# Bias rows of two projections summed by TensorE, and VectorE's first tasks in another order

## The chip, the cores and the metric

The kernel runs on the 8 cores of one Trainium2 chip. Each core computes one sequence (4096 rows of 1024 features) of a batch of 8, with the same program and the same weights. The cores exchange nothing. The metric is the device time in microseconds (us) of the slowest core; less is better.

Each core has TensorE (PE: matmuls, from SBUF into PSUM), VectorE (DVE), ScalarE (ACT), GpSimd (POOL), and SyncE (SP), which here only issues DMAs. Each engine has a queue of its own and works it off in order; semaphores are all that ties the engines together. What the prediction speaks of is which engine waits for which at the start of the program.

## What is computed

Only the parts of the reference that the first phase of the kernel touches are kept here. `x` is normalised twice (`_layernorm`, then again with `ln1_g` and `ln1_b`), giving `h`.

```python
h = _layernorm(x, ln1_g, ln1_b)
v = h @ Wv + bv
log_f = jax.nn.log_sigmoid(h @ Wf + bf)
log_i = jax.nn.log_sigmoid(h @ Wi + bi)
o = jax.nn.sigmoid(h @ Wo + bo)
...
attn = scores @ v          # causal, with decays from log_f and log_i
x = x + o * attn
...
W1 = _compose_weight(fc1_logits, fc1_A, fc1_B)   # top 32 of 256 low-rank weights
W2 = _compose_weight(fc2_logits, fc2_A, fc2_B)
```

The kernel folds the gain `ln1_g` into the weights (Wv scaled row by row) and the shift `ln1_b` into the bias: with `b1 = ln1_b`, the bias row of the first projection is `b1 @ Wv + bv`, and that of the second is `b1 @ Wo + bo`. These are **the two bias rows**, 1024 numbers each, needed in all 128 partitions, since they are added to every row of `v` and `o`. After the attention comes a feed-forward block (W1, W2 with 3072 hidden features), then a second one (4096 hidden features) whose weights are composed on the chip from gathered low-rank parts. Neither is touched by the change.

## The kernel before, in words

All work is in tiles of 128 rows of `x`, numbered t = 0 to 31. The phases are: the **start** (weights and the first six tiles are loaded and prepared), the **loop** over k = 0 to 31 (one tile of attention in each round), the rest of the composition of the first composed weight, the first feed-forward block, the second composition, and the second feed-forward block. The change touches the start alone.

In the start, Wv arrives in 8 chunks of 128 rows (512 KB each, f32, 128 partitions x 1024), called v0 to v7, in the 8 staging buffers `stg`; Wo arrives in 8 more, o0 to o7, in the same buffers. Chunk u has a use on two engines:

- ScalarE scales it by `ln1_g` and casts it to bf16 (`scale_w`, one instruction, semaphore `s_wsc`);
- VectorE adds it, times the column of `b1` that belongs to it, to an accumulator `accv` or `acco` (`chunk`, semaphore `s_wac`). The first chunk also gets `bv` or `bo` added into partition 0.

SP may load an o chunk into a buffer only when both are done with the v chunk in it (`s_wsc` and `s_wac`). When the eight are summed, TensorE multiplies the accumulator by a matrix of ones (`bias_row`, two f32 matmuls into PSUM `psC`), which sums over the partitions and spreads the result over all of them, and VectorE copies psC to `bvp` or `bop`.

For each of the tiles x0 to x5, the start has a chain over four engines: `stats(t)` on VectorE (mean and variance) -> `rstd(t)` on POOL -> `rows_of_h(t)` on ScalarE (two instructions: `hrow`, the normalised row in bf16, and `xs`) -> `to_cols(t)` on TensorE (8 transposes) -> `take_cols(t)` on ScalarE (copy to `hT`). Besides these the start has the top-k selection (`topk_rank`, `topk_weight`, `topk_slot`, `topk_place` on VectorE, with three tiny matmuls on TensorE between them; it ends in `idxu`, `s_idx`, which the gathers of POOL need), the projections of tile 0 (`proj_v(0)`, 16 matmuls; `evac_v(0)` on VectorE; `proj_o(0)`), and the gates of tiles 0 to 3 (`gate_z`, `gate_cols`, `gate_bc` on TensorE; `gates1` to `gates4` on VectorE and ScalarE).

The order of all this is written by hand. The list `START` gives the order of loads for SP, of work for ScalarE, and, before the change, of work for VectorE too; `TAKE` says after which entry ScalarE takes the columns of a tile. TensorE has its own written order.

The loop begins on TensorE when `bop` has been copied out of psC (`s_bp` 2): `gate_den(0)`, then `num(0)`, the first matmul of round 0. In round 0, VectorE does `stats(6)`; POOL's `rstd(6)` waits for it, and behind that, in POOL's queue, stand the four gathers `gather_b(0, ...)` into `blk`. The first `compose` on TensorE, which stands in round 2, waits for these gathers and for `resw`, which ScalarE makes in rounds 0 and 1 (`scale_a`). Ahead of `rstd(6)` POOL has `gather_a(2)` and `gather_a(3)`, which wait for `s_wsc` 16 and `s_wac` 16, since they write into the last staging buffers.

Of the kernel before, what the change touches and what calls it, by code (L numbers as in the profile page):

```python
# [50 lines left out]
def build_program():  # L51
# [221 lines left out]
    with nc.Block() as block:  # L273
# [291 lines left out]
        def _(e):  # L565
# [136 lines left out]
            gate_bc(0, 1)
            e.wait_ge(s_wac, 16)
            e.wait_ge(s_bp, 1)
            bias_row(acco)
# [117 lines left out]
        def _(v):  # L823
# [20 lines left out]
            def chunk(u):  # L844
                a, c = (accv, acco)[u // 8], u % 8
                v.wait_ge(s_stg[u % 8], 16 * (u // 8 + 1))
                if c == 0:
                    v.tensor_scalar(a, stg[u % 8], cst[:, C_B1:C_B1 + 1], None, op0=ALU.mult).then_inc(s_wac, 1)
                    v.wait_ge(s_rows, 16)
                    v.wait_ge(s_wac, u + 1)  # L850
                    r = u // 8 * D
                    v.tensor_tensor(a[0:1, :], a[0:1, :], rows[0:1, r:r + D], op=ALU.add).then_inc(*dv.up())
                    v.wait_ge(*dv.now())
                else:
                    v.wait_ge(s_wac, u)
                    v.scalar_tensor_tensor(a, stg[u % 8], cst[:, C_B1 + c:C_B1 + c + 1], a,
                                           op0=ALU.mult, op1=ALU.add).then_inc(s_wac, 1)
# [528 lines left out]
```

## Time and profile before

| | |
|---|---|
| Median of 3 runs | 2405.53 us (2405.48 to 2406.17) |
| Profiled execution, its time | 2406.65 us |
| Its span (first to last instruction of the slowest core, core 5) | 2405.1 us |
| Spans of the 8 cores | 2393.9 to 2405.1 us |
| TensorE busy on core 5 | 2302.3 us (96%) |
| VectorE, ScalarE, POOL busy | 957.3, 742.3, 376.6 us |
| First matmul of the loop (`num(0)`) on core 5 | 85.66 us |
| First `compose` on core 5 | 115.19 us |

A busy share is an average over very different phases. TensorE is nearly always busy after the loop has begun, and mostly idle before. So the table says little about the start, and the start is read from the timelines of single engines between 0 and 90 us. In a timeline a row is a run of like instructions; `[9.22 <-PE psB L685]` means that the engine had been idle for 9.22 us, and that the wait ended when the instruction of line 685 on TensorE was done.

### The profile page before, as it was taken

What the parts mean: (1) busy time and instruction counts of PE and PEld (TensorE: products, weight loads), DVE (VectorE), ACT (ScalarE), POOL (GpSimd) and SP (SyncE); (2) the same over time, 40 slices, a digit from 0 to 9 for tenths busy, and PEclk for the clock granted to TensorE, in tenths of its full rate; (3) what the DMA queues carried; (4) which work ended last, traced back from release to release, by engine and by line L of the source; (5) the groups of instructions that cost most, each with busy time, mean ns of one, the idle gap of its engine ahead of it and who ended that gap; (6) DMA issues with size and microseconds to landing.
All of it is one profiled execution on the core that took longest, in us unless ns stands there. A gap on an engine that the chain in (4) does not pass through costs nothing.

```text
span 2405.1 us, 31250 instructions; the slowest of 8 cores (2393.9 to 2405.1 us)
## 1 busy us (share of the span) xinstructions
PE 2302.3 (96%) x11028; PEld 1052.2 (44%) x11028; DVE 957.3 (40%) x1601; ACT 742.3 (31%) x1020; POOL 376.6 (16%) x462
## 2 busy tenths in 40 slices
PE   2699999999999999999999999999999999999998
PEld 1244444444444444444444444444444444444443
DVE  5576666654766876786763000010101010010101
ACT  4553444421432443343253111303121221213030
POOL 1222222201232232233233110000000000000000
PEclk9799999999999999999999999999999999999999
DMA  7559667668744344344358665021102111111101
GB/s 230 132 176 169 142 147 153 135 149 213 229 147 117 110 140 136 106 122 142 94 149 239 118 122 105 18 70 36 71 18 71 36 53 52 36 53 36 53 18 53
DMA packets 134121, 264.36 MB, mean 110 GB/s; under 512 B 74321, under 2 KB 74449, under 8 KB 130513
## 3 DMA queue, kind: packets, MB, share of 16 engines
q1 hardware_dynamic: 117074, 191.06, 25.9%
q0 software_dynamic: 12288, 62.92, 14.9%
q10 hardware_dynamic: 4608, 8.39, 0.9%
q8 instruction: 92, 1.51, 0.3%
q14 instruction: 59, 0.48, 0.1%
HBM read 224.59 MB, written 79.69 MB: 127 GB/s over the span
## 4 chain that ended last, share of the span: by engine, by line
PE 86%; DVE 4%; issue 3%; ACT 3%; DMA 2%; POOL 1%; DVEq 0%; SPq 0%; ACTq 0%; POOLq 0%
PE psC L796 9%; PE psA L816 9%; PE psB L816 9%; PE psD L656 7%; PE psC L743 6%; PE psB L757 6%; PE psA L757 6%; PE psD L796 5%; PE psE L796 5%; PE psC L780 4%; PE psB L569 3%; PE psA L569 3%; PE psD L743 3%; PE psE L743 3%; PE psE L780 2%
## 5 line engine op out<-in xcount | busy, mean ns | idle before, releaser
L825 DVE BATCH_NORM_STATS2 st<-psA 128x6 f32<-128x512 f32 x16 | 11.2, 699 | 774.5 <-PE psA L816 774.5
L796 PE MATMUL psC<-xnT,w1c_b 128*128 128x512 bf16 x1024 | 231.5, 379 | 1.2 <-ACT w2c_b L1299 1.2
L816 PE MATMUL psA<-w2c_b,gT 128*128 128x512 bf16 x1024 | 223.6, 379 | 0.0
L438 POOL TENSOR_TENSOR mva<-mva,powc 128x1 f32<-128x1 f32 x64 | 48.8, 763 | 1115.3 <-DVE mva L842 1103.1
L816 PE MATMUL psB<-w2c_b,gT 128*128 128x512 bf16 x960 | 209.6, 379 | 0.0
L656 PE MATMUL psD<-blk,resw 128*128 128x512 bf16 x864 | 198.2, 383 | 7.2 <-DMA blk<-b1t,idxu 4.0
L743 PE MATMUL psC<-h2T,w1a_b 128*128 128x512 bf16 x768 | 173.6, 379 | 1.7 <-ACT wst L1197 1.3
L757 PE MATMUL psA<-w2a_b,mT 128*128 128x512 bf16 x768 | 168.4, 379 | 0.0
L757 PE MATMUL psB<-w2a_b,mT 128*128 128x512 bf16 x768 | 168.4, 379 | 0.0
L796 PEld LDWEIGHTS psC<-xnT,w1c_b 128*128 128x128 bf16 x1024 | 100.2, 98 | 122.2 <-issue 1.7
L816 PEld LDWEIGHTS psA<-w2c_b,gT 128*128 128x128 bf16 x1024 | 100.0, 98 | 121.0
L1104 DVE SCALAR_TENSOR_TENSOR prel<-prel 128x512 f32<-128x512 f32 x192 | 136.6, 725 | 32.5 <-ACT prel L1276 32.5
L816 PEld LDWEIGHTS psB<-w2c_b,gT 128*128 128x128 bf16 x960 | 94.1, 98 | 113.1
L1316 ACT ACTIVATE gT<-psC 128x512 bf16<-128x512 f32 x128 | 76.3, 597 | 211.5 <-PE psC L796 211.5
L656 PEld LDWEIGHTS psD<-blk,resw 128*128 128x128 bf16 x864 | 84.2, 98 | 108.4 <-issue 12.7
L569 PE MATMUL psA<-wv_b,hT 128*128 128x512 bf16 x512 | 120.9, 391 | 5.2 <-ACT wv_b L1162 5.2
L796 PE MATMUL psE<-xnT,w1c_b 128*128 128x512 bf16 x512 | 121.0, 379 | 0.0
L796 PE MATMUL psD<-xnT,w1c_b 128*128 128x512 bf16 x512 | 121.0, 379 | 0.0
L569 PE MATMUL psB<-wo_b,hT 128*128 128x512 bf16 x512 | 117.6, 383 | 3.4 <-ACT wo_b L1162 3.4
L743 PEld LDWEIGHTS psC<-h2T,w1a_b 128*128 128x128 bf16 x768 | 74.2, 98 | 95.1 <-issue 7.5
L757 PEld LDWEIGHTS psB<-w2a_b,mT 128*128 128x128 bf16 x768 | 75.2, 98 | 90.6
L757 PEld LDWEIGHTS psA<-w2a_b,mT 128*128 128x128 bf16 x768 | 75.1, 98 | 90.7
(181 smaller groups left out, 2888.8 us busy)
## 6 DMA issues: line engine op xcount, KB each, us to landing
xs<-x SPq DMA_DIRECT2D x32, 512.0 KB, 11.0
xb_scr<-xs SPq DMA_DIRECT2D x32, 512.0 KB, 7.5
xa<-xb_scr SPq DMA_DIRECT2D x32, 512.0 KB, 4.2
xr<-xb_scr SPq DMA_DIRECT2D x32, 512.0 KB, 3.6
xo<-x SPq DMA_DIRECT2D x32, 512.0 KB, 4.4
x_scr<-yb SPq DMA_DIRECT2D x32, 512.0 KB, 5.2
x1r<-x_scr SPq DMA_DIRECT2D x32, 512.0 KB, 4.0
out<-fo SPq DMA_DIRECT2D x31, 512.0 KB, 2.9
```

Of the source, the lines that this page charges most:

```text
L438: e.tensor_tensor(m[:, 3:4], m[:, 2:3], powc[:, 0:1], op=ALU.pow).then_inc(*po.up())
L569: mm = e.matmul(ps[:, n * 512:(n + 1) * 512], hT[t % HT][:, c * 128:(c + 1) * 128], w[:, c * 1024 + n * 512:c * 1024 + (n + 1) * 512], sta ...
L656: mm = e.matmul(cbank(j), resw[:, (i // 4) * 8192 + q * 512 + (i % 4) * 128:(i // 4) * 8192 + q * 512 + (i % 4 + 1) * 128], blk[n % 2][:, ...
L743: mm = e.matmul(fcb[j % 4], w1a_b[:, c * HA + fb * 128:c * HA + (fb + 1) * 128], h2T[g % 2][:, c * 512:(c + 1) * 512], start=(c == 0), sto ...
L757: mm = e.matmul(psAB[u % 2][:, n * 512:(n + 1) * 512], mT[:, fb * 512 + i * 128:fb * 512 + (i + 1) * 128], w2a_b[:, fb * 1024 + n * 512:fb ...
L780: mm = e.matmul(fcb[j % 4], blk2[n % 2][:, q * 512 + (fb % 4) * 128:q * 512 + (fb % 4 + 1) * 128], resw2[:, h * 8192 + q * 512:h * 8192 + ...
L796: mm = e.matmul(fcb[j % 4], w1c_b[:, o:o + 128], xnT[g % 2][:, c * 512:(c + 1) * 512], start=(c == 0), stop=(c == 7))
L816: mm = e.matmul(psAB[u % 2][:, n * 512:(n + 1) * 512], gT[:, fb * 512 + i * 128:fb * 512 + (i + 1) * 128], w2c_b[:, fb * 1024 + n * 512:fb ...
L825: v.bn_stats(st[p][:, 0:6], src[:, 0:512]).then_inc(*dv.up())
L1104: v.scalar_tensor_tensor(pr, pr, 0.01, pr, op0=ALU.mult, op1=ALU.max).then_inc(s_lk, 1)
L1316: a.activation(gT[:, fb * 512:(fb + 1) * 512], fcb[i % 4], AF.Gelu_apprx_tanh).then_inc(s_ge, 1)
```

## The change

The accumulators `accv` and `acco`, the VectorE function `chunk` and the TensorE function `bias_row` are gone. TensorE now does the sum itself, chunk by chunk: the stationary operand of a matmul is the column of `b1` for this chunk, repeated 128 times, the moving operand is the raw f32 chunk in its staging buffer, and the 8 chunks accumulate in psC; a ninth pair of matmuls, with one partition, adds `bv` or `bo`. That is 36 f32 matmuls of 512 columns where there were 4. `s_wac` is now raised by TensorE. VectorE's order is written out anew, without the chunks; x1 and x2 come earlier in `START`, `TAKE` has new places, and on ScalarE the exponentials of `gates4(0, 1)` stand ahead of the scaling of o7.

```diff
-    START = ["x0", "v0", "v1", "v2", "v3", "x1", "v4", "v5", "v6", "v7", "x2", "x3", "o0", "o1", "x4",
+    START = ["x0", "v0", "v1", "x1", "v2", "v3", "v4", "v5", "x2", "v6", "v7", "x3", "o0", "o1", "x4",
              "o2", "o3", "x5", "o4", "o5", "o6", "o7"]
...
+            def bias(u):
+                c = u % 8
+                e.wait_ge(s_stg[u % 8], 16 * (u // 8 + 1))
+                if u == 8:
+                    e.wait_ge(s_bp, 1)
                 for n in range(2):
-                    mm = e.matmul(psC[:, n * 512:(n + 1) * 512], ones, acc[:, n * 512:(n + 1) * 512], start=True, stop=True)
-                mm.then_inc(s_bm, 1)
+                    mm = e.matmul(psC[:, n * 512:(n + 1) * 512], cst[:, C_B1 + c:C_B1 + c + 1].to_broadcast([128, 128]),
+                                  stg[u % 8][:, n * 512:(n + 1) * 512], start=(c == 0), stop=False)
+                mm.then_inc(s_wac, 1)
+                if c == 7:
+                    r = u // 8 * D
+                    for n in range(2):
+                        mm = e.matmul(psC[:, n * 512:(n + 1) * 512], one_row, rows[0:1, r + n * 512:r + (n + 1) * 512],
+                                      start=False, stop=True)
+                    mm.then_inc(s_bm, 1)
...
-            for s in START:
...
-                    chunk(chunk_no(s))
...
+            stats(0)
+            gate_bias()
+            stats(1)
+            topk_rank()
+            stats(2)
+            topk_weight()
+            v.wait_ge(s_bm, 1)
+            v.tensor_copy(bvp, psC).then_inc(s_bp, 1)
+            stats(3)
+            topk_slot()
+            v.wait_ge(s_bp, 1)
+            evac_v(0)
+            stats(4)
+            topk_place()
+            stats(5)
+            v.wait_ge(s_ini, 5)
+            gates1(0)
+            gates2(0)
+            gates3(0)
+            gates4(0, 0)
             gates4(0, 1)
...
-            TAKE = {"v1": 0, "v4": 1, "o1": 2, "x4": 3, "o3": 4}
+            TAKE = {"v1": 0, "v4": 1, "v7": 2, "o0": 3, "o3": 4}
```

TensorE's order in the start. First, the kernel before, from its third entry on (a row is a run of like instructions; `hrow`, `hT` and `stg` carry buffer numbers; L589 are transposes, L569 a projection, L670 `bias_row`, L677, L685 and L692 the top-k's tiny matmuls).

```order
L589 MATMUL psD<-idb,hrow_125 128x128 x8
L677 MATMUL psB<-tks,cst_sb 128x4
L589 MATMUL psD<-idb,hrow_126 128x128 x8
L569 MATMUL psA<-wv_b,hT_128 128x512 x16
L685 MATMUL psB<-tks,osc 32x2 x4
L670 MATMUL psC<-accv,cst_sb 128x512 x2
L589 MATMUL psD<-idb,hrow_127 128x128 x8
L692 MATMUL psB<-tks,cst_sb 128x4
```

The same place of the changed kernel (L587 are the transposes, L674 a chunk's pair of matmuls, L680 the pair that adds `bv`, L693 and L701 the first two tiny matmuls of the top-k).

```order
L674 MATMUL psC<-stg_104,cst_sb 128x512 x2
L674 MATMUL psC<-stg_105,cst_sb 128x512 x2
L587 MATMUL psD<-idb,hrow_125 128x128 x8
...
L587 MATMUL psD<-idb,hrow_126 128x128 x8
L693 MATMUL psB<-tks,cst_sb 128x4
L674 MATMUL psC<-stg_108,cst_sb 128x512 x2
L674 MATMUL psC<-stg_109,cst_sb 128x512 x2
L674 MATMUL psC<-stg_110,cst_sb 128x512 x2
L674 MATMUL psC<-stg_111,cst_sb 128x512 x2
L680 MATMUL psC<-rows_sb,cst_sb 128x512 x2
L587 MATMUL psD<-idb,hrow_127 128x128 x8
L701 MATMUL psB<-tks,osc 32x2 x4
```

Two chunks now stand ahead of the first transposes, and the last four of Wv with the `bv` pair stand between the first tiny matmul of the top-k and the third tile's transposes. The end of the start on TensorE, before (L615 and L622 are `gate_cols` and `gate_bc`, L608 is the loop's `gate_den`):

```order
L589 MATMUL psD<-idb,hrow_126 128x128 x8
L615 MATMUL psE<-lg_71,cst_sb 128x4
L622 MATMUL psE<-tlf,cst_sb 128x256
L569 MATMUL psB<-wo_b,hT_128 128x512 x16
L622 MATMUL psE<-tlf,cst_sb 128x256
L670 MATMUL psC<-acco,cst_sb 128x512 x2
L608 MATMUL psE<-ocb,pm_141 128x1
```

And in the changed kernel, where L613 and L620 are the gates' matmuls and L567 is `proj_o(0)`:

```order
L587 MATMUL psD<-idb,hrow_126 128x128 x8
L674 MATMUL psC<-stg_108,cst_sb 128x512 x2
L674 MATMUL psC<-stg_109,cst_sb 128x512 x2
L613 MATMUL psE<-lg_71,cst_sb 128x4
L620 MATMUL psE<-tlf,cst_sb 128x256 x2
L674 MATMUL psC<-stg_110,cst_sb 128x512 x2
L674 MATMUL psC<-stg_111,cst_sb 128x512 x2
L680 MATMUL psC<-rows_sb,cst_sb 128x512 x2
L567 MATMUL psB<-wo_b,hT_128 128x512 x16
```

Both `gate_bc` now run ahead of `proj_o(0)`, and the last two chunks with the `bo` pair stand between them. On VectorE, the stretch from the top-k's rank to its weight, before (L856 is a chunk's multiply and add, L825 to L837 are `stats`):

```order
L933 COPY tks<-cst_sb 128x2 x2
L825 BN_STATS st_52<-xs_117 128x6
L826 BN_STATS st_52<-xs_117 128x6
L828 BN_AGGR mv_54<-st_52 128x2
L837 SCALAR_TENSOR_TENSOR mv_54<-cst_sb,mv_54 128x2
L856 SCALAR_TENSOR_TENSOR accv<-stg_108,cst_sb,accv 128x1024
L856 SCALAR_TENSOR_TENSOR accv<-stg_109,cst_sb,accv 128x1024
L856 SCALAR_TENSOR_TENSOR accv<-stg_110,cst_sb,accv 128x1024
L856 SCALAR_TENSOR_TENSOR accv<-stg_111,cst_sb,accv 128x1024
L937 TENSOR_REDUCE tks<-psB 128x2
```

And in the changed kernel (L845 to L857 are `stats`, L986 is the copy of the first bias row):

```order
L938 COPY tks<-cst_sb 128x2 x2
L845 BN_STATS st_51<-xs_118 128x6
L846 BN_STATS st_51<-xs_118 128x6
L848 BN_AGGR mv_55<-st_51 128x2
L857 SCALAR_TENSOR_TENSOR mv_55<-cst_sb,mv_55 128x2
L942 TENSOR_REDUCE tks<-psB 128x2
...
L986 COPY bvp<-psC 128x1024
L845 BN_STATS st_52<-xs_119 128x6
```

The tile at this place is x2 (`xs_118`) where it was x1, no chunk stands there, and the copy to `bvp` stands ahead of the statistics of x3.

## Rows read from the trace of the kernel before

**Rows 1.** The page, part 4: share of the ending chain by engine.

```profile
PE 86%; DVE 4%; issue 3%; ACT 3%; DMA 2%; POOL 1%; DVEq 0%; SPq 0%; ACTq 0%; POOLq 0%
```

**Rows 2.** The cores: span and mean granted TensorE clock.

```profile
core 1: 2393.9 us, clock 0.992
...
core 5: 2405.1 us, clock 0.990
```

**Rows 3.** Timeline of TensorE, core 5: start us, length us, instructions, [idle <- releaser].

```profile
17.52 1.01 PE L589 MATMUL psD<-idb,hrow 128*128 128x128 bf16 x8 [6.83 <-DVE zb L962]
...
40.41 6.34 PE L569 MATMUL psA<-wv_b,hT 128*128 128x512 bf16 x16 [5.18 <-ACT wv_b L1162]
...
48.85 0.61 PE L589 MATMUL psD<-idb,hrow 128*128 128x128 bf16 x8
...
57.81 0.83 PE L600 MATMUL psE<-wpr,hT 128*128 128x2 bf16 x24
...
71.54 1.19 PE L622 MATMUL psE<-tlf,cst_sb 128*128 128x256 f32 x2
76.15 5.55 PE L569 MATMUL psB<-wo_b,hT 128*128 128x512 bf16 x16 [3.42 <-ACT wo_b L1162]
...
81.97 1.88 PE L670 MATMUL psC<-acco,cst_sb 128*128 128x512 f32 x4
...
85.66 0.59 PE L632 MATMUL psC<-vt,pm 128*128 128x512 bf16 x2
...
115.19 6.50 PE L656 MATMUL psD<-blk,resw 128*128 128x512 bf16 x16 [4.03 <-DMA blk<-b1t,idxu]
```

**Rows 4.** Timeline of VectorE, core 5.

```profile
14.66 0.75 DVE L848 TENSOR_SCALAR accv<-stg,cst_sb 128x1024 f32<-128x1024 f32 x1 [2.81 <-DMA stg<-wv]
...
17.18 4.05 DVE L856 SCALAR_TENSOR_TENSOR accv<-stg,cst_sb,accv 128x1024 f32<-128x1024 f32 x3
...
27.96 0.68 DVE L825 BATCH_NORM_STATS2 st<-xs 128x6 f32<-128x512 f32 x1
...
29.66 0.22 DVE L837 SCALAR_TENSOR_TENSOR mv<-cst_sb,mv 128x2 f32<-128x2 f32 x1
...
47.21 0.15 DVE L949 COPY tks<-psB 32x4 f32<-32x4 f32 x1 [9.22 <-PE psB L685]
...
72.90 0.15 DVE L887 COPY gg<-psE 128x4 f32<-128x4 f32 x1
...
73.56 0.60 DVE L900 SCALAR_TENSOR_TENSOR em<-psE,cc,cst_sb 128x128 f32<-128x128 f32 x2
...
83.95 1.22 DVE L998 COPY bop<-psC 128x1024 f32<-128x1024 f32 x1 [1.04 <-PE psC L670]
```

**Rows 5.** Timeline of ScalarE, core 5.

```profile
22.20 0.48 ACT L1211 ACTIVATE tks<-cst_sb,tks 128x2 f32<-128x2 f32 x2 [1.25 <-DVE tks L912]
...
32.73 1.24 ACT L1150 ACTIVATE hrow<-xs,mv 128x1024 bf16<-128x1024 f32 x1 [9.02 <-POOL mv L434]
33.88 1.23 ACT L1151 ACTIVATE xs<-xs,mv 128x1024 f32<-128x1024 f32 x1
...
36.05 1.00 ACT L1157 ACTIVATE hT<-psD 128x1024 bf16<-128x1024 bf16 x1
36.95 3.21 ACT L1162 ACTIVATE wv_b<-stg,cst_sb 128x1024 bf16<-128x1024 f32 x3
```

**Rows 6.** Timeline of POOL, core 5: `rstd(0)`.

```profile
12.00 0.71 POOL L432 TENSOR_TENSOR mv<-mv,powc 128x2 f32<-128x2 f32 x1 [10.81 <-DVE mv L837]
12.90 0.27 POOL L434 TENSOR_SCALAR mv<-mv 128x2 f32<-128x2 f32 x1 [0.19 <-POOL mv L432]
```

**Rows 7.** A window, core 5: window, length, busy by engine, PEclk, DMA share, GB/s.

```profile
55.00:60.00 5.00, 1.63 (x32) 1.58 (x32) 4.69 (x7) 1.86 (x2) 2.09 (x2) 0.50 0.00 0
```

**Rows 8.** Timeline of TensorE, core 1: the first compose.

```profile
108.02 3.61 PE L656 MATMUL psD<-blk,resw 128*128 128x512 bf16 x16 [2.39 <-ACT resw L1167]
```

**Rows 9.** Timeline of TensorE, core 6: the first compose.

```profile
109.47 5.30 PE L656 MATMUL psD<-blk,resw 128*128 128x512 bf16 x16 [2.31 <-ACT resw L1167]
```

More of the change, by code:

```diff
@@ L667, in _ @@
             e.matmul(psA[:, 0:2], one_row, rows[0:1, 2 * D:2 * D + 2], start=False, stop=True).then_inc(s_zbm, 1)
-            def bias_row(acc):
-                for n in range(2):
-                    mm = e.matmul(psC[:, n * 512:(n + 1) * 512], ones, acc[:, n * 512:(n + 1) * 512], start=True, stop=True)
-                mm.then_inc(s_bm, 1)
+            def bias(u):
[3 more added lines that the diff above has]
+                    e.wait_ge(s_bp, 1)
+                for n in range(2):
+                    mm = e.matmul(psC[:, n * 512:(n + 1) * 512], cst[:, C_B1 + c:C_B1 + c + 1].to_broadcast([128, 128]),
[7 more added lines that the diff above has]
+                    mm.then_inc(s_bm, 1)
+            bias(0)
+            bias(1)
             e.wait_ge(s_ini, 5)
             to_cols(0, psDt)
+            bias(2)
+            bias(3)
+            to_cols(1, psDt)
             e.wait_ge(s_tkv, 2)
             e.matmul(psB[:, 512:516], ones, tks[:, 16:20], start=True, stop=True).then_inc(s_tkp, 1)
-            to_cols(1, psDt)
-            e.wait_ge(s_wsc, 8)
-            proj_v(0)
+            for u in range(4, 8):
+                bias(u)
+            to_cols(2, psDt)
             e.wait_ge(s_tkv, 3)
@@ L687, in _ @@
             mm.then_inc(s_tkp, 1)
-            e.wait_ge(s_wac, 8)
-            bias_row(accv)
-            to_cols(2, psDt)
+            e.wait_ge(s_wsc, 8)
+            proj_v(0)
+            to_cols(3, psDt)
             e.wait_ge(s_tkv, 4)
@@ L693, in _ @@
                      stop=True).then_inc(s_tkp, 1)
-            to_cols(3, psDt)
+            bias(8)
+            bias(9)
             gate_z(0)
+            bias(10)
+            bias(11)
             to_cols(4, psDt)
+            bias(12)
+            bias(13)
             gate_cols(0)
             gate_bc(0, 0)
+            gate_bc(0, 1)
+            bias(14)
+            bias(15)
             e.wait_ge(s_wsc, 16)
@@ L701, in _ @@
             proj_o(0)
[L702 to L705, printed above, removed]
             e.wait_ge(s_bp, 2)
@@ L842, in stats1 @@
                 v.tensor_scalar(m[:, 2:3], m[:, 1:2], EPS, None, op0=ALU.add).then_inc(done, 1)
[L844 to L857, printed above, removed]
             def evac_v(t):
@@ L975, in _ @@
             v.memset(stS, 0.0).then_inc(s_ini, 1)
-            for s in START:
-                if s[0] == "x":
-                    stats(int(s[1:]))
-                elif s[0] in "vo":
-                    chunk(chunk_no(s))
-                if s in between:
-                    between[s]()
-                if s == "o1":
-                    v.wait_ge(s_bm, 1)
-                    v.tensor_copy(bvp, psC).then_inc(s_bp, 1)
-                    v.wait_ge(s_bp, 1)
-                    evac_v(0)
-                if s == "o4":
-                    v.wait_ge(s_ini, 5)
-                    gates1(0)
-                if s == "o5":
-                    gates2(0)
-                if s == "o6":
-                    gates3(0)
-                    gates4(0, 0)
+            stats(0)
[18 more added lines that the diff above has]
+            gates4(0, 0)
             gates4(0, 1)
```

6 lines of the change are left out of this document (1 added, 5 removed).

## The prediction, made before the changed kernel ran

> **What bounds the kernel now.** I read the chain that ended last first: 86% of it is TensorE [rows 1], so a change that leaves TensorE's work after the start alone can only move the moment at which the dense part begins. The view of the cores shows spans from 2393.9 to 2405.1 us at the same granted clock [rows 2]; the slowest is core 5, and I work on it. The timelines then show the start. TensorE's first matmul of the loop, `num(0)`, is at 85.66 us, and the first compose at 115.19, after 4.03 us of waiting for POOL's gathers [rows 3]. These gathers stand behind `rstd(6)`, and so behind `stats(6)` of round 0. So both ends of the first stall hang on the beginning of round 0, at a fixed distance of 115.19 - 85.66 = 29.5 us, and a start that is shorter by some time should give that time to the end.
>
> What sets 85.66? Not TensorE, which is idle in most of the start, as the long gaps between its rows show [rows 3]. Not the loads alone: between 55 and 60 us the DMA share is 0.00 [rows 7], so all chunks are in 25 us before round 0. It is a chain that goes round the engines, and VectorE is its busiest link: each chunk costs it about 1.3 us (4.05 for three) [rows 4], it does them in the hand-written order between the statistics, and so x2 and x3 get their statistics late. The wait of 9.22 us at 47.21 is for TensorE's tiny matmul, which stood behind `proj_v(0)`, which waited 5.18 us for ScalarE, which had waited 9.02 us for x1's statistics at 32.73 [rows 3 to 5].
>
> **The change, part by part.** *Removed:* per projection one scaling (0.75), one row addition and seven multiply-adds of about 1.3 us on VectorE [rows 4], over 20 us in all, and four f32 matmuls.
>
> *Added:* 36 f32 matmuls of 512 columns. I call the pair of one chunk a unit; there are 18 (16 chunks and two bias pairs). The nearest row is the old pair, the same shape, type and PSUM tile, at full clock: 1.88 us [rows 3]. In it is the tail of the last matmul, about 0.16 (two bf16 matmuls take 0.59 and sixteen 3.61, so 0.216 for each further one) [rows 3, 8]: 1.72 in a stream. What is different is that the stationary operand is a repeated column and the moving one a fresh chunk; no row has this. Lower bound: bf16 matmuls, 16 in 3.61 [rows 8], so 0.45 for two; upper bound: 1.72 at half clock, 3.44. The repeated column is loaded while the matmul before it streams, so I take 1.72. All units at full clock are 31 us, and TensorE has the room for them; but 12 of the 18 stand in front of something that is waited for.
>
> The Trainium skill would make a unit cheaper: TensorE: Matmul & The Clock Gate, section Part 2 on the back-to-back issue gap, gives about 131 ns for each matmul of 512 columns in a stream, and FP8 and Floating Point Precision, section TensorE Precision Notes, four passes for true f32, so a unit would be eight passes, 1.05 us (an estimate from the two pages), and the sum below 8 us shorter. The trace does not bear the first out: a bf16 matmul of 512 columns takes 226 ns in a stream (3.61 by 16) [rows 8].
>
> *Moved:* I lay the changed order out with the lengths of the rows. The first Wv chunk is in at 14.6 [rows 4].
> - TensorE is slow at this time (eight transposes 1.01 us at 17.52, but 0.61 at 48.85) [rows 3]. `proj_v(0)`, 3.62 us at full rate, took 6.34, so the clock rose about 5.5 us into it [rows 3]. So the first unit takes 3.4 (18.0), the second about 2.6, and x0's transposes are done at 21.2, 2.7 later than before (18.5).
> - ScalarE: take the columns 0.9, x1's two rows 2.3, two scalings 2.1, the exponentials 0.5 [rows 5]: 27.0. VectorE's rank waits for these now. With its last step and the tiny matmul: 27.6.
> - TensorE: four units and the bias pair, 8.6: 36.2. VectorE waits for that, then copies 1.2 (1.22 in the other copy) [rows 4]: 37.5. So `stats(3)` starts at 37.5 where it was 47.3 (47.21 plus the copy).
> - `stats(3)` 1.9 [rows 4] (39.4). POOL: between 1.2 (12.00 to 13.17) [rows 6] and 2.85 (from the end of `stats(1)`, 29.88, to 32.73) [rows 4, 5]; I take 2.0 (41.4). `hrow` 1.2 (42.7), transposes and a tiny matmul 0.9 (43.6).
> - TensorE: two units 3.4 (47.0), `gate_z` 0.8 (47.8), two units 3.4 (51.3), transposes 0.6 (51.9).
> - ScalarE: take x4's columns 1.0, x5's rows 2.3, one scaling 1.0, two tiny activations 0.5: 56.7. The two units put behind the transposes are hidden by this. VectorE and the first gate matmuls, at full clock: 1.6 (58.3). `gates3`, `gates4(0, 0)`: from 72.90 to 74.16 before, 1.3 (59.6) [rows 4]. `gate_bc(0, 1)` 0.6 (60.2).
> - TensorE: the last two units and the bias pair 5.1 (65.3); `bop` is copied behind the projection's back; `proj_o(0)` 3.6 where it took 5.55 (69.0) [rows 3]. `num(0)` at 69.2.
>
> 85.66 - 69.2 = 16.5 us. SP's issues past the moved x loads cost nothing: the loads end by 55 [rows 7], and the chunks o4 to o7 are needed after that. POOL's `gather_a(2)` waits for `s_wac` 16 at 63.6 and o7's scaling at 63, before 76; so it is 13 us earlier and lands before round 0. ScalarE's tiny work moved ahead of o7 costs it a short wait for `gate_bc(0, 1)`, covered by the two units that TensorE then runs.
>
> From this I take the clock. The sum has TensorE at full rate from 20 us on, with pauses in it: 24.7 to 27.1, about 1.4 at 41.9, 1.8 before 57 and 1.3 before 59.6. A pause of 2.3 us can cost the clock: on core 6, after one of 2.31, the compose took 5.30; on core 1, after 2.39, it took 3.61 [rows 8, 9]. So one fall costs 1.7, or 2.9 as on core 5 (6.50 against 3.61) [rows 3, 8]. I take one fall, 2.5: **14.0 us**. After round 0 nothing differs. Against its own span that is 2405.1 - 14.0 = 2391.1; the profiled execution's own time is 1.5 above its span, 2406.65, and the median of the runs shown is 1.1 below that, 2405.53; so for the median 2405.5 - 14.0 = **2391.5 us**.
>
> **Rivals.**
> - *A, the clock holds.* The pauses are too short to matter: 16.5 us, 2389.0. With a second fall the forecast ends at 2394. For it: the units make TensorE far denser than it was; before, it lay idle for 6.83 us ahead of x0's transposes alone [rows 3]. Against: core 6's 2.31 us.
> - *B, the gain is partly given back.* Several falls, each on units, or the gathers take longer once all cores begin round 0 together (before, core 1 had its first compose at 108.02, 7.2 us ahead of core 5 [rows 3, 8]). Price: gathers, up to the 4.03 us that core 5 waited already [rows 3]; three falls 7.5 in all. 5 to 12 us gained, 2393.5 to 2400.5.
> - *C, slower.* One mechanism: f32 units with pauses do not raise the clock, and TensorE runs the start at 1.2 GHz. For it: in this trace the clock has been seen to rise under bf16 matmuls only, and it was 0.50 between 55 and 60 us, with TensorE busy for 1.63 of 5 [rows 7]. Against: here it would be busy nearly throughout, and it would be busier still when slow. Price: 1.72 for each of the 12 units on the path, 20.6, and about 4.4 for what else is on it (the second unit 0.8, `proj_o(0)` 1.9, since it then takes its 5.55 again, transposes and the gates' matmuls 1.7): 25.0 - 16.5 = 8.5 slower, 2414. It decides from the tenth slow unit on (16.5 by 1.72 = 9.6); with six to ten of them there is no measurable change. The Trainium skill speaks for a milder form: TensorE: Matmul & The Clock Gate, section Part 1, says that the array's default state is throttled and that bursts with waits between them fall back to it; by core 6's row the trace agrees.
> - *D, the loads bind.* Units cannot run before their chunks. In the layout o4 is used at 52 and the rest later, and the loads were over by 55 with a stall of SP in them; it costs nothing here, at most 2 us on cores with slow loads, and stays inside the forecast.
>
> **How the numbers follow.** A measurement of this kernel tells 0.2% (4.8 us) from no change. Forecast, 12 to 16 us gained (2389.5 to 2393.5): 0.48. A, or more than it: 0.17. B: 0.20. No measurable change (half of the units slow): 0.07. C: 0.08. Faster 0.85, same 0.07, slower 0.08. Range: from 2386 (A with a POOL step at its short end twice, 1.6, and a shorter tail) to 2401, the end of B; it leaves out C, the unchanged case and a little of A.
>
> **What would show it.** `num(0)` of the slowest core near 70 us (right: 68 to 74; C: 90 or more). L674 pairs of 1.7 us each in a stream, the first two slower. `stats(3)` near 37.5, behind a wait of VectorE for L680. A compose that still waits for the gathers, 29 to 30 us after `num(0)`. Transposes of 1.01 instead of 0.61 after 25 us would be falls of the clock. It would be wrong if a unit costs over 2.5 us at full clock, if the distance from `num(0)` to the first compose grows, or if ScalarE, not TensorE, turns out to set the end of the start.

## The result, and the profile after

| | before | after |
|---|---|---|
| time of the comparison, us | 2405.5 (2405.48 to 2406.17) | 2391.9 to 2393.4 |
| ratio | | 0.9946, 95% interval 0.9928 to 0.9963 |
| gain, us | | 13.0 (8.9 to 17.3) |
| `num(0)`, mean over the cores read | 83.5 (eight cores) | 70.7 (four cores) |
| first compose, mean over the cores read | 111.7 | 100.2 |

The change is faster by 13.0 us; 14.0 were forecast, and the measured times lie within the range given. In the profiled execution of the changed kernel cores 0 to 3 showed a low granted clock, as happens with some cores in some executions of any kernel; its spans and rows are therefore read on cores 4 to 7 alone, and the times given below leave such executions out (a ratio may hold one in which only two cores were touched). On cores 4 to 7 alone, `num(0)` was at 84.1 and the first compose at 112.9 before.

The view of the cores, after, for cores 4 to 7 (before, [rows 2]):

```profile
core 4: 2385.9 us, clock 0.995
core 5: 2392.2 us, clock 0.994
core 6: 2389.3 us, clock 0.996
core 7: 2384.6 us, clock 0.997
```

Core 5 is again the slowest of them, 12.9 us shorter than its 2405.1. The timeline of TensorE on core 5 answers to [rows 3]; L674 is a run of chunk matmuls, and each chunk's pair stands as four records:

```profile
12.48 6.39 PE L674 MATMUL psC<-stg,cst_sb 128*128 128x512 f32 x8
...
19.16 3.65 PE L674 MATMUL psC<-stg,cst_sb 128*128 128x512 f32 x8
...
25.57 0.35 PE L693 MATMUL psB<-tks,cst_sb 128*128 128x4 f32 x2 [2.31 <-DVE tks L932]
25.79 7.11 PE L674 MATMUL psC<-stg,cst_sb 128*128 128x512 f32 x16
32.83 1.98 PE L680 MATMUL psC<-rows_sb,cst_sb 1*128 1x512 f32 x4
...
40.90 0.61 PE L587 MATMUL psD<-idb,hrow 128*128 128x128 bf16 x8 [1.64 <-ACT hrow L1153]
...
41.75 5.39 PE L674 MATMUL psC<-stg,cst_sb 128*128 128x512 f32 x8
46.98 0.99 PE L598 MATMUL psE<-wpr,hT 128*128 128x2 bf16 x32
...
51.35 0.61 PE L587 MATMUL psD<-idb,hrow 128*128 128x128 bf16 x8
...
57.26 0.36 PE L613 MATMUL psE<-lg,cst_sb 128*128 128x4 f32 x2 [1.81 <-DVE lg L882]
...
60.05 1.19 PE L620 MATMUL psE<-tlf,cst_sb 128*128 128x256 f32 x2 [1.53 <-DVE em L905]
61.03 5.93 PE L674 MATMUL psC<-stg,cst_sb 128*128 128x512 f32 x8
66.90 1.98 PE L680 MATMUL psC<-rows_sb,cst_sb 1*128 1x512 f32 x4
68.81 3.63 PE L567 MATMUL psB<-wo_b,hT 128*128 128x512 bf16 x16
...
72.48 0.59 PE L630 MATMUL psC<-vt,pm 128*128 128x512 bf16 x2
...
102.94 5.45 PE L654 MATMUL psD<-blk,resw 128*128 128x512 bf16 x16 [5.46 <-DMA blk<-b1t,idxu]
```

TensorE's idle gaps of 5 to 9 us are gone; the largest between the first unit and `num(0)` is 2.31. `num(0)` is at 72.48 where it was at 85.66, and the compose still waits for the gathers. From the compose's end to the end of the span it is 2281.8 to 2283.8 us on these four cores, 2282.2 to 2283.4 before: nothing behind the start differs.

The timeline of VectorE on core 5 (before, [rows 4]) has the copy of the bias row, the statistics of x3 and the next copy:

```profile
34.91 1.23 DVE L986 COPY bvp<-psC 128x1024 f32<-128x1024 f32 x1 [6.05 <-PE psC L680]
36.06 0.68 DVE L845 BATCH_NORM_STATS2 st<-xs 128x6 f32<-128x512 f32 x1
...
68.98 1.22 DVE L1001 COPY bop<-psC 128x1024 f32<-128x1024 f32 x1 [6.96 <-PE psC L680]
```

VectorE now waits 6.05 us for TensorE's sum. ScalarE (core 5, before [rows 5]) waits 2.92 us for POOL ahead of x3's `hrow`, and 2.96 us for TensorE's transposes ahead of x4's columns.

```profile
39.41 1.24 ACT L1153 ACTIVATE hrow<-xs,mv 128x1024 bf16<-128x1024 f32 x1 [2.92 <-POOL mv L432]
...
52.06 1.02 ACT L1160 ACTIVATE hT<-psD 128x1024 bf16<-128x1024 bf16 x1 [2.96 <-PE psD L587]
...
62.63 1.13 ACT L1165 ACTIVATE wo_b<-stg,cst_sb 128x1024 bf16<-128x1024 f32 x1
```

### The profile page after: what moved, and what is told of

Same layout as the page of the kernel before. It is cut to its first block, busy times and chain, and to the rows that moved or that the text cites. A ratio compares the mean times of both kernels' runs of the same rounds, so it can differ in the third digit from the quotient of the medians.

```text
span 2716.9 us, 31338 instructions; the slowest of 8 cores (2384.6 to 2716.9 us)
## 1 busy us (share of the span) xinstructions
PE 2659.3 (98%) x11092; PEld 1142.0 (42%) x11092; DVE 938.2 (35%) x1583; ACT 746.8 (27%) x1020; POOL 371.9 (14%) x462
## 4 chain that ended last, share of the span: by engine, by line
PE 92%; DVE 3%; issue 2%; ACT 2%; DMA 1%; POOL 0%; SPq 0%; DVEq 0%; ACTq 0%; POOLq 0%
PE psC L816 10%; PE psA L836 10%; PE psB L836 9%; PE psB L777 7%; PE psA L777 7%; PE psC L763 7%; PE psD L654 6%; PE psE L816 5%; PE psD L816 5%; PE psC L800 5%; PE psD L763 3%; PE psE L763 3%; PE psB L567 3%; PE psA L567 3%; PE psE L800 2%; PE psD L800 2%
## 5 line engine op out<-in xcount | busy, mean ns | idle before, releaser
L845 DVE BATCH_NORM_STATS2 st<-psA 128x6 f32<-128x512 f32 x16 | 11.2, 700 | 970.2 <-PE psA L836 970.2
L816 PE MATMUL psC<-xnT,w1c_b 128*128 128x512 bf16 x1024 | 280.0, 436 | 1.2 <-ACT w2c_b L1301 1.2
L836 PE MATMUL psA<-w2c_b,gT 128*128 128x512 bf16 x1024 | 271.6, 436 | 0.0
L836 PE MATMUL psB<-w2c_b,gT 128*128 128x512 bf16 x960 | 254.7, 436 | 0.0
L763 PE MATMUL psC<-h2T,w1a_b 128*128 128x512 bf16 x768 | 196.3, 415 | 1.8 <-ACT wst L1200 1.3
L777 PE MATMUL psB<-w2a_b,mT 128*128 128x512 bf16 x768 | 193.4, 419 | 0.0
L777 PE MATMUL psA<-w2a_b,mT 128*128 128x512 bf16 x768 | 193.2, 419 | 0.0
L836 PEld LDWEIGHTS psA<-w2c_b,gT 128*128 128x128 bf16 x1024 | 111.4, 109 | 157.5 <-issue 157.5
L816 PE MATMUL psD<-xnT,w1c_b 128*128 128x512 bf16 x512 | 145.6, 436 | 0.0
L816 PE MATMUL psE<-xnT,w1c_b 128*128 128x512 bf16 x512 | 145.6, 436 | 0.0
L800 PE MATMUL psC<-resw,blkb 128*128 128x512 bf16 x512 | 137.2, 437 | 0.0
L654 PEld LDWEIGHTS psD<-blk,resw 128*128 128x128 bf16 x864 | 84.1, 98 | 105.0 <-issue 8.5
L567 PE MATMUL psA<-wv_b,hT 128*128 128x512 bf16 x512 | 117.4, 383 | 0.0
```

Source lines behind the costliest of these rows:

```text
L567: mm = e.matmul(ps[:, n * 512:(n + 1) * 512], hT[t % HT][:, c * 128:(c + 1) * 128], w[:, c * 1024 + n * 512:c * 1024 + (n + 1) * 512], sta ...
L654: mm = e.matmul(cbank(j), resw[:, (i // 4) * 8192 + q * 512 + (i % 4) * 128:(i // 4) * 8192 + q * 512 + (i % 4 + 1) * 128], blk[n % 2][:, ...
L763: mm = e.matmul(fcb[j % 4], w1a_b[:, c * HA + fb * 128:c * HA + (fb + 1) * 128], h2T[g % 2][:, c * 512:(c + 1) * 512], start=(c == 0), sto ...
L777: mm = e.matmul(psAB[u % 2][:, n * 512:(n + 1) * 512], mT[:, fb * 512 + i * 128:fb * 512 + (i + 1) * 128], w2a_b[:, fb * 1024 + n * 512:fb ...
L800: mm = e.matmul(fcb[j % 4], blk2[n % 2][:, q * 512 + (fb % 4) * 128:q * 512 + (fb % 4 + 1) * 128], resw2[:, h * 8192 + q * 512:h * 8192 + ...
L816: mm = e.matmul(fcb[j % 4], w1c_b[:, o:o + 128], xnT[g % 2][:, c * 512:(c + 1) * 512], start=(c == 0), stop=(c == 7))
```

## The experiments

The theory: the start is a ring, a chain that goes round through VectorE, POOL, ScalarE and TensorE. The gain needs both the sum's move off VectorE and the earlier tiles; the cost left in it is the falls of TensorE's clock (two on core 5) and the units on the path. The rivals: that one part of the change alone brings the gain, and that the units themselves, not the waits, now set the start. `num(0)` is read on every core of each run, and the time is set beside it.

### One part alone

The first kernel is the one before with the new `START` and `TAKE`, that is, the new order of loads, of ScalarE and of VectorE, and VectorE still summing (`topk_slot` stands a place later, behind x3). TensorE keeps its old written order:

```diff
-    START = ["x0", "v0", "v1", "v2", "v3", "x1", "v4", "v5", "v6", "v7", "x2", "x3", "o0", "o1", "x4",
+    START = ["x0", "v0", "v1", "x1", "v2", "v3", "v4", "v5", "x2", "v6", "v7", "x3", "o0", "o1", "x4",
...
-            TAKE = {"v1": 0, "v4": 1, "o1": 2, "x4": 3, "o3": 4}
+            TAKE = {"v1": 0, "v4": 1, "v7": 2, "o0": 3, "o3": 4}
```

> The kernel before with the new order of loads and tasks alone (START and TAKE of the change, the slot of the top-k behind x3); VectorE still sums the chunks. Theory, the two parts need each other: VectorE still has 21 us of chunks between the statistics, so x2 and x3 come hardly earlier; num(0) of an undisturbed core at 79 to 84 us (81 to 86 before, 69 to 73 in the changed kernel), time 0 to 3 us less than before, no measurable difference. Rival, the order makes the gain: num(0) at 75 or less, 8 us or more gained.

Measured: ratio 0.9992 (0.9981 to 1.0003), no difference; `num(0)` at 80.0 to 83.8, mean 82.3. VectorE, TensorE and ScalarE on its core 3:

```profile
31.12 0.69 DVE L825 BATCH_NORM_STATS2 st<-xs 128x6 f32<-128x512 f32 x1
...
36.44 0.69 DVE L825 BATCH_NORM_STATS2 st<-xs 128x6 f32<-128x512 f32 x1
...
40.59 5.60 PE L569 MATMUL psA<-wv_b,hT 128*128 128x512 bf16 x16 [11.12 <-ACT wv_b L1162]
...
48.28 0.61 PE L589 MATMUL psD<-idb,hrow 128*128 128x128 bf16 x8
...
48.99 1.02 ACT L1157 ACTIVATE hT<-psD 128x1024 bf16<-128x1024 bf16 x1 [8.65 <-PE psD L589]
...
83.50 0.59 PE L632 MATMUL psC<-vt,pm 128*128 128x512 bf16 x2
```

`proj_v(0)` starts where it did before (40.41, [rows 3]), after a wait of 11.12 us for ScalarE. The reason I had expected, that x2 and x3 come hardly earlier, is only in part what happened. The statistics of x2 start at 31.12, some 5 us later than in the changed kernel (26.07), since chunks stand ahead of them on VectorE; `proj_v(0)` is as much later than the changed kernel's (35.64). But those of x3 start at 36.44, where they started at about 47.3 before and at 36.06 in the changed kernel. The time is lost behind that: in TensorE's old order the transposes of x2 stand behind `proj_v(0)` and the bias row, at 48.28, and ScalarE waits 8.65 us for them before it gets to x3's rows.

The second kernel is the changed one, TensorE's order included, with the old `START` and `TAKE`, and VectorE's list as it was, without the chunks:

```diff
-    START = ["x0", "v0", "v1", "x1", "v2", "v3", "v4", "v5", "x2", "v6", "v7", "x3", "o0", "o1", "x4",
+    START = ["x0", "v0", "v1", "v2", "v3", "x1", "v4", "v5", "v6", "v7", "x2", "x3", "o0", "o1", "x4",
...
-            TAKE = {"v1": 0, "v4": 1, "v7": 2, "o0": 3, "o3": 4}
+            TAKE = {"v1": 0, "v4": 1, "o1": 2, "x4": 3, "o3": 4}
```

> The changed kernel (sums on TensorE) with the old order: START and TAKE as before, VectorE's tasks in the old order with the chunks left out. Theory, the two parts need each other: x1 stands behind four chunks and behind the rank again, x2 behind v7, and now the units of 1.7 us stand in TensorE's queue too, so what VectorE saves is lost in waits; num(0) at 80 to 87, within 4 us of before. Rival, moving the sums off VectorE makes the gain and the order nothing: num(0) at 69 to 75, 9 us or more gained.

Measured: ratio 1.0012 (0.9997 to 1.0026), no difference; `num(0)` mean 84.3, if anything later than before. VectorE and ScalarE on its core 1:

```profile
40.80 0.15 DVE L954 COPY tks<-psB 32x4 f32<-32x4 f32 x1 [7.96 <-PE psB L701]
...
44.26 1.24 ACT L1153 ACTIVATE hrow<-xs,mv 128x1024 bf16<-128x1024 f32 x1 [7.60 <-POOL mv L432]
...
57.77 1.24 ACT L1153 ACTIVATE hrow<-xs,mv 128x1024 bf16<-128x1024 f32 x1 [8.16 <-POOL mv L432]
```

Over twenty microseconds of work are off VectorE, and ScalarE waits 7.60 and 8.16 us for statistics of tiles that come late: VectorE itself waits 7.96 us for the top-k's tiny matmul, which stands behind four units on TensorE, and only then starts on x3.

So the sums on TensorE gain nothing without the new `START` and `TAKE`, and these gain nothing with TensorE's old order: the first rival falls for the two parts that were run. How much of the gain needs the sums to leave VectorE is not shown. The kernel that would tell, VectorE still summing with TensorE's transposes and projection in the new order, was not run: x3's statistics at 36.44 speak for its gaining something, x2's at 31.12 for less than the change does.

### Two units once more, near the end of the start

```diff
             gate_bc(0, 1)
             bias(14)
+            again(14)
+            again(15)
             bias(15)
```

`again(u)` is the pair of chunk u, added a second time, so the sum of the second projection's bias is off by these two chunks.

> The changed kernel with the last two units (o6 and o7) issued once more ahead of the second bias pair; the second bias row is not the reference's. Theory: they are on the path one for one, so num(0) moves from 68.6 to 72.5 to 72 to 76.5, +3.4 to +4 us (the first two run at the low clock in part, the added ones then mostly at the high one); the time is 2395 to 2397 instead of 2392. Rival, the loads, ScalarE or the gathers set the end of the start: less than +1 us.

Measured: 2396.5 and 2397.2 in two executions (no interval); `num(0)` mean 74.4, against 71.0 in a second run of the changed kernel, described next: 3.4 later, for two units of 1.74. At this place a unit is paid in full.

> The changed kernel once more, beside the others of this call: num(0) at 68 to 75 us on all cores, the first compose 26 to 30.5 behind it, time 2390 to 2394 (13 us less than before), falls of the clock at the units of 41 and 60 us on some cores.

Measured: 2392.4 in one execution; `num(0)` 67.7 to 73.2, mean 71.0, compose mean 99.3, on all eight cores. The start is where it was on the first run. Two units take 5.37 to 5.40 at the place of the row at 41.75 on four of the eight cores and 3.70 on the other four; at the place of the row at 61.03 they take 4.83 to 6.09 on all eight.

### Pauses filled with matmuls that compute nothing

In three pauses of TensorE (8, 9 and 7 bf16 matmuls of 384 columns into unused PSUM columns):

```diff
+            def fill(n, o):
+                for i in range(n):
+                    e.matmul(psB[:, o:o + 384], hT[0][:, 0:128], wv_b[:, 0:384], start=True, stop=True)
...
             proj_v(0)
+            fill(8, 640)
             to_cols(3, psDt)
...
+            fill(9, 128)
             gate_cols(0)
             gate_bc(0, 0)
+            fill(7, 128)
             gate_bc(0, 1)
```

> The changed kernel with dummy bf16 matmuls of 384 columns, whose result nothing reads, in three pauses of TensorE: 8 ahead of x3's transposes, 9 ahead of the first gate matmul, 7 between the two gate sums (1.3, 1.4 and 1.1 us at full clock, each shorter than its pause). Theory: two falls of the clock cost 1.7 us (two units in 5.39 instead of 3.65) and 2.9 us (5.93 instead of 3.65, and 1.19 instead of 0.59) on core 5; with the pauses filled they don't happen: num(0) at 66 to 69.5, 3 to 4.5 us less than the changed kernel, near 2388.5. Rival, the falls come from something else (load on the chip, f32 matmuls): the units at 41 and 60 us still take over 5 us, and the time is as in the changed kernel or a little more.

Measured: ratio 0.9944 (0.9931 to 0.9957), 2390.2 to 2391.6 and one execution of 2397.4; `num(0)` 65.9 to 70.9, mean 68.3, 2.7 earlier. TensorE on its core 2:

```profile
39.72 3.70 PE L674 MATMUL psC<-stg,cst_sb 128*128 128x512 f32 x8
...
56.33 0.67 PE L620 MATMUL psE<-tlf,cst_sb 128*128 128x256 f32 x2 [0.39 <-DVE em L912]
56.84 3.60 PE L674 MATMUL psC<-stg,cst_sb 128*128 128x512 f32 x8
```

Two units take 3.70 and 3.60 where the change's core 5 took 5.39 and 5.93, and they do so on all eight cores: with the pauses filled the clock does not fall behind them. On three cores it fell after the pause that had been left as it was; core 7:

```profile
23.95 0.36 PE L697 MATMUL psB<-tks,cst_sb 128*128 128x4 f32 x2 [2.31 <-DVE tks L939]
24.16 8.81 PE L674 MATMUL psC<-stg,cst_sb 128*128 128x512 f32 x16
...
35.71 5.30 PE L567 MATMUL psA<-wv_b,hT 128*128 128x512 bf16 x16
```

8.81 for four units instead of 7.11. So the cause of the long units at these two places is settled, the pauses ahead of them. Of the 2.7 us, 0.3 is a first chunk that came earlier. The latest `num(0)` moved from 73.2 to 70.9, and the time can't be told from the change's own (0.9946, 0.9928 to 0.9963); 3 to 4.5 us had been forecast.

### Units put where TensorE pauses

The same, with real work: chunks 4, 8 and 14 into the pauses, chunk 15 ahead of the second `gate_bc`; on ScalarE the exponentials of `gates4(0, 1)` go back behind the scaling of o7.

```diff
             to_cols(1, psDt)
+            bias(4)
...
-            for u in range(4, 8):
+            for u in range(5, 8):
...
             proj_v(0)
+            bias(8)
             to_cols(3, psDt)
...
-            bias(8)
             bias(9)
...
+            bias(14)
             gate_cols(0)
             gate_bc(0, 0)
-            gate_bc(0, 1)
-            bias(14)
             bias(15)
+            gate_bc(0, 1)
```

> The changed kernel with units moved into TensorE's pauses: the fifth unit ahead of the top-k's first tiny matmul (pause 2.31 us), the ninth ahead of x3's transposes (1.64), the fifteenth ahead of the first gate matmul (1.81), the sixteenth between the two gate sums (1.53); on ScalarE o7's scaling goes back ahead of the last exponentials. Theory: four units of 1.7 us leave the path and the clock doesn't fall, so num(0) comes at 62 to 67 us (68.6 to 72.5 in the changed kernel), 5 to 7 us gained on it, time 2384 to 2388. Rival, with the units gone from the path ScalarE or the loads set the end: num(0) at 68 or more, under 3 us gained.

Measured: ratio 0.9915 (0.9896 to 0.9935), 2381.2 to 2383.8; `num(0)` 60.8 to 63.5, mean 62.4; compose mean 91.3. TensorE on its core 0, and `proj_v(0)` on its core 5:

```profile
21.02 1.94 PE L674 MATMUL psC<-stg,cst_sb 128*128 128x512 f32 x4
23.49 0.36 PE L694 MATMUL psB<-tks,cst_sb 128*128 128x4 f32 x2 [0.54 <-DVE tks L933]
...
46.33 5.37 PE L674 MATMUL psC<-stg,cst_sb 128*128 128x512 f32 x12
...
52.89 1.88 PE L674 MATMUL psC<-stg,cst_sb 128*128 128x512 f32 x4
...
60.80 0.59 PE L630 MATMUL psC<-vt,pm 128*128 128x512 bf16 x2
```

```profile
32.64 5.30 PE L567 MATMUL psA<-wv_b,hT 128*128 128x512 bf16 x16
```

The order has a unit where the pauses of 2.31, 1.64, 1.81 and 1.53 us were; as each unit is 1.74, that removes 1.74 + 1.64 + 1.74 + 1.53 = 6.7 of the 8.6 us by which `num(0)` comes earlier than in the second run of the change. The rest is the clock: added up over TensorE's long rows behind the first transposes, the time above their lengths at full rate is 3.6 us in the mean in the second run of the change and 1.2 here, while the first transposes end 0.3 later here. 5 to 7 us had been forecast. What is left of the clock's cost is no longer behind a pause: `proj_v(0)` takes 5.1 to 5.3 us instead of 3.6 on six of the eight cores, and TensorE's longest pause between the first transposes and this row is 0.55 us. Why it falls there, the runs don't show.

### The chunks' pairs cut to four columns

All chunks but the first of each projection multiply 4 columns instead of 512; for the other columns the sum is left out.

```diff
+                    w_ = 512 if c == 0 else 4
-                    mm = e.matmul(psC[:, n * 512:(n + 1) * 512], cst[:, C_B1 + c:C_B1 + c + 1].to_broadcast([128, 128]),
-                                  stg[u % 8][:, n * 512:(n + 1) * 512], start=(c == 0), stop=False)
+                    mm = e.matmul(psC[:, n * 512:n * 512 + w_], cst[:, C_B1 + c:C_B1 + c + 1].to_broadcast([128, 128]),
+                                  stg[u % 8][:, n * 512:n * 512 + w_], start=(c == 0), stop=False)
```

> The changed kernel with 14 of the 16 chunk units cut from 512 to 4 columns a matmul (the first of each projection stays whole): the sum over the chunks is left out for the other columns. It measures what the units still cost. Theory: ScalarE's order and the waits between engines then set the start, and a sparse TensorE falls to the low clock; of the 1.3 us saved on each of the 10 short units on the path (13 us) 3 to 7 come through: num(0) at 63 to 69. Rival, the 12 units are on the path one for one whatever else is: num(0) at 60 or less. Rival, the units cost nothing any more: num(0) as in the changed kernel, 69 or more.

Measured: ratio 0.9947 (0.9916 to 0.9979), 2388.4 to 2389.7 and one execution of 2393.3; `num(0)` 66.5 to 70.8, mean 68.9, only 2.1 earlier than with whole units, where 3 to 7 had been forecast. TensorE on its core 5:

```profile
46.14 1.01 PE L675 MATMUL psC<-stg,cst_sb 128*128 128x4 f32 x8
53.75 0.56 PE L613 MATMUL psE<-lg,cst_sb 128*128 128x4 f32 x2 [6.60 <-DVE lg L883]
...
59.68 3.78 PE L681 MATMUL psC<-rows_sb,cst_sb 1*128 1x512 f32 x4
63.39 5.89 PE L567 MATMUL psB<-wo_b,hT 128*128 128x512 bf16 x16
69.32 0.59 PE L630 MATMUL psC<-vt,pm 128*128 128x512 bf16 x2
```

Where the units were, TensorE waits: 6.60 us for ScalarE's `ln` and VectorE. And the clock falls: the pair for `bo` takes 3.78 instead of 1.98 and `proj_o(0)` 5.89 instead of 3.63, 4.1 us given back in two rows. Over all long rows the low clock costs 8.9 us here in the mean, against 3.6 in the second run of the change. So the 2.1 us are what is left of the shorter units after some 5 us more at the low clock; with the clock held they might have been worth up to some 7, an estimate from these sums (2.1 + 8.9 - 3.6) that no run tests. The second rival holds for the last units, two of which cost 3.4; of those in the middle, the two put behind x4's transposes lie beside ScalarE's chain, where TensorE now waits instead.

### The gathers ahead of `rstd(6)`

```diff
             for q in range(4):
                 gather_a(q)
+            for i in range(4):
+                gather_b(0, i)
             for k in range(NT):
                 if k + AHEAD < NT:
                     rstd(k + AHEAD)
-                if k == 0:
-                    for i in range(4):
-                        gather_b(0, i)
```

> The changed kernel with one more edit: POOL issues the four gathers of the first block ahead of its rstd(6), not behind it. Theory: after the change the first compose still hangs on these gathers, 28.6 to 30.5 us behind num(0); issued 8 to 10 us earlier they are in before it, and ScalarE's resw is last, 26 to 27 us behind num(0): 2 to 4 us gained on the changed kernel, time near 2389. Rival, the wait is not on the order of issue but on what the transfers can move: the compose stays 28.5 us or more behind num(0), nothing gained.

Measured: ratio 0.995 (0.9931 to 0.997), 2390.1 to 2390.8, and one execution of 2393.6; the compose is 26.4 to 27.1 us behind `num(0)` where it was 26.4 to 30.5, and takes 3.61 on every core. POOL on its core 3:

```profile
72.70 0.94 POOL L452 DMA_INDIRECT blk<-b1t,idxu  x1 [0.27 <-issue]
...
81.06 1.62 POOL L430 TENSOR_TENSOR mv<-mv,powc 128x2 f32<-128x2 f32 x1 [3.79 <-DVE mv L856]
```

The mechanism is as forecast; a gain in the time is not shown, as the ratio is that of the change (0.9946). The next edit has ScalarE scale the first residual blocks ahead of round 0 as well:

```diff
+            a.wait_ge(s_bm, 2)
+            scale_a(0)
+            scale_a(1)
             for k in range(NT):
...
-                if k in (0, 1, 3, 5):
-                    q = (0, 2, 0, 4, 0, 6)[k]
+                if k in (0, 3, 5):
+                    q = (2, 0, 0, 4, 0, 6)[k]
```

> The same, and ScalarE makes the first two parts of resw ahead of round 0 (after the second bias pair, while it would be idle for some 10 us) and the next two in round 0. Theory: the compose then waits for neither and starts when TensorE gets there, 24.5 to 26 us behind num(0): 4 to 6 us gained on the changed kernel, time 2386 to 2388. Rival, ScalarE's earlier work delays the tanh of rounds 0 and 1, or x6's rows, and that is paid back: under 2 us.

Measured: ratio 0.9949 (0.9927 to 0.997), 2388.6 and 2393.0. On cores 4 to 7 the compose stands 24.8 to 24.9 us behind `num(0)` and waits for nothing. But on cores 0 and 1 round 0 itself, `num(0)` to `num(1)`, grew to 15.9 and 15.6 us from about 12. What was won at one end was lost at the other.

### Together

Units in the pauses, with the early gathers and the early scaling:

> All of these edits together (units in the pauses, gathers and resw early). Theory: the gains add, since one set ends at num(0) and the other lies between num(0) and the first compose: num(0) at 62 to 67 and the compose 24.5 to 26.5 later, 9 to 12 us gained on the changed kernel, time 2380 to 2384. Rival, the gathers for resw (issued after the last scaling, just ahead of the earlier num(0)) now come too late: the gains add to less than 8.

Measured: ratio 0.9909 (0.989 to 0.9929), 2381.1 to 2384.6, no more than the packed units alone. Round 0 takes 18.0 and 17.8 us on cores 2 and 3. VectorE on its core 3, and the window around it (columns as in [rows 7]):

```profile
70.47 1.28 DVE L1012 SCALAR_TENSOR_TENSOR ab<-stS,eg,psC 128x1024 f32<-128x1024 f32 x1 [4.81 <-remote]
```

```profile
65.00:70.00 5.00, 0.00 (x0) 0.00 (x0) 0.65 (x1) 3.07 (x3) 1.87 (x2) 0.94 1.02 252
```

VectorE stands 4.81 us ahead of an instruction whose operands were ready, while the gathers fill the DMA engines (share 1.02). The trace names no releaser on the core itself. Waits of 3.2 to 4.9 us at this instruction stand on two cores here and on four of the run before, the two runs with both edits; with the early gathers and the scaling left in its place the longest is 0.90. The same with the gathers alone, ScalarE's scaling left in its place:

> The packed order and the four gathers ahead of rstd(6), without the early resw. Theory: num(0) at 61 to 65 as in packed, the compose 26.5 behind it and no longer 26.5 to 30.5: 0 to 4 us less than packed by core, 1 to 3 on the slowest, 2379 to 2381. Rival, as in the version with all edits: the 16 MB of gathers at the loop's start hold up other transfers, some cores lose up to 6 us in round 0, and nothing is gained on packed (2381 to 2384).

Measured: ratio 0.9896 (0.9855 to 0.9937), 2380.0 to 2383.4; `num(0)` mean 61.9, compose mean 88.9. This is 9 to 12 us below the 2392.4 of the changed kernel, measured beside it. It is the lowest ratio of all, but its interval covers that of the packed units alone, so what the early gathers add is not shown in the time; in the mean the compose comes 2.5 us earlier. TensorE on its core 3:

```profile
91.12 3.61 PE L653 MATMUL psD<-blk,resw 128*128 128x512 bf16 x16 [1.42 <-ACT resw L1170]
```

## Why the prediction was right, point by point

**The ring, and VectorE as its busiest link.** The ring is right: followed step by step from engine to engine, it gives the start within a few microseconds (the table below). That VectorE's chunks made x2 and x3 late is only part of it. With `START` and `TAKE` alone and all chunks still on VectorE, x2's statistics come 5 us later than in the changed kernel, but x3's as early as there, and nothing is gained: ScalarE then waits 8.65 us for transposes that stand late in TensorE's old order. What the sum's move itself is worth stays open.

**A fixed distance behind `num(0)`.** Right within 1 us for the slowest core: 29.5 was taken, 30.5 measured. By core it is not fixed: 26.7 to 29.8 before, 28.6 to 30.5 on cores 4 to 7 after, 26.4 to 30.5 in the second run, where the mean is 28.3, as before (28.2). On core 5 TensorE comes 13 us earlier and waits 5.46 instead of 4.03 us for the gathers, so 0.9 us of the gain is lost there; the compose itself then takes 5.45 instead of 6.50.

**1.72 us for a unit.** Right: sixteen records, four units, take 7.11 with the tail, (7.11 - 0.16) / 4 = 1.74. A unit is thus eight times 0.217. The Trainium skill, FP8 and Floating Point Precision, section TensorE Precision Notes, gives four passes for true f32, and with two matmuls the trace agrees, at the 0.22 us of a bf16 matmul and not at the 131 ns that the Trainium skill gives in TensorE: Matmul & The Clock Gate, Part 2, on the back-to-back issue gap, which the prediction weighed.

**Rival C, that f32 units do not raise the clock.** Refuted at once: the first two units take 6.39 us, the next two 3.65 (at half clock throughout two units would take twice 3.44, so 6.9, each time). Its milder form, that the clock falls back behind waits, is what happened, in the two falls below.

**The layout.** The chain was followed step by step; against it on core 5:

| | laid out | measured |
|---|---|---|
| first unit starts | 14.6 | 12.5 |
| x0's transposes done | 21.2 | 19.3 |
| first tiny matmul of the top-k done | 27.6 | 25.9 |
| bias pair done, copy starts | 36.2 | 34.9 |
| `stats(3)` starts | 37.5 | 36.1 |
| `hrow(3)` done | 42.7 | 40.7 |
| x4's transposes done | 51.9 | 52.0 |
| `ln` done | 56.7 | 56.8 |
| second `gate_bc` done | 60.2 | 61.2 |
| last bias pair done | 65.3 | 68.9 |
| `num(0)` | 69.2, with a fall 71.7 | 72.5 |

The first chunk came 2.1 us earlier than in the run it was taken from, and POOL's step was 1.4 us, where 2.0 had been chosen between 1.2 and 2.85.

**The clock: the mis-sized term.** One fall at 2.5 us was taken. On core 5 there were two: the pair of units at 41.75 took 5.39 (1.74 more than 3.65), and behind the pauses of 1.81 and 1.53 the second `gate_bc` took 1.19 (0.67 at full clock) and the units at 61.03 took 5.93 (2.28 more). That is 1.7 + 2.8 = 4.5 us. Without them `num(0)` is at 68.0, against 69.2 - 2.1 = 67.1 in the layout with the early chunk. Over the eight cores of the second run the falls cost 3.6 us in the mean. So the forecast of 14.0 lies near the measured 13.0 partly by luck: the early chunk and POOL's shorter step (2.1 and 0.6) offset 2.0 us of falls that were not priced. My rows had shown a fall behind a pause of 2.31 us and none behind one of 2.39, and from them I took one fall; core 5 kept its clock behind its own 2.31 and lost it behind 1.64.

**Twelve units on the path.** That the last ones are on it is shown: two more cost 3.4 us. The price of 20.6 us for twelve at half the clock was not tested. With fourteen units cut short the start is 2.1 us shorter, but the clock was lower in that run, so this does not give the price either. In the layout the question did no harm, since it followed each engine in turn.

**What stays open.** What the change would gain with the sums left on VectorE and TensorE's order new. Why the clock falls at `proj_v(0)` in the packed order. Why VectorE stands still for 3.2 to 4.9 us with gathers and scaling both early. It was also not tried to give the changed kernel's SP another order of loads.

## What to carry to other kernels

Where a chain goes round several engines, a part of a new order can measure as zero because another engine's old order takes over as the wait: here over 20 us off VectorE brought nothing with the tiles in the old order, and statistics some 11 us earlier brought nothing with TensorE in its old order. So lay out the new order engine by engine, and when a part measures as zero, read which engine is waited for before concluding what it was worth. Then look at what TensorE does in each of its pauses: independent matmuls put there were worth their own length and most of the clock behind the pause (8.6 us here for four moved chunks). Cutting matmuls short made TensorE sparser and lowered its clock, so a run of that kind mixes the two effects.

## What the runs showed of the hardware that was not expected

*Short pauses cost the clock, on some cores.* After 1.64 us of waiting core 5 ran the following units at a lower rate (5.39 for two); after a pause of 2.31 core 5 kept it (7.11 for four, at 25.79), and core 7 of the run with filled pauses did not (8.81). The same order of instructions thus costs 1.7 us on one core and nothing on another, and matmuls that compute nothing made `num(0)` 2.7 us earlier in the mean. The packed order had falls on six of eight cores (`proj_v(0)` in 5.1 to 5.3 us) with no pause over 0.55 us between the first transposes and that row.

*The granted clock is recorded as full where it isn't, at the start.* A window of the changed kernel, core 5:

```profile
12.50:18.50 6.00, 6.00 (x9) 2.55 (x9) 3.97 (x16) 5.55 (x5) 1.25 (x2) 1.00 0.99 312
```

PEclk reads 1.00, and the units in it take 6.39 us for two, against 3.65 for the next two. Here only the lengths of known instructions tell the rate. The Trainium skill, TensorE: Matmul & The Clock Gate, section Part 1, warns that clock records on trn2 can be unreliable and should be cross-checked; this row bears it out.
